# Graph attention with the exponential split into a row factor and a column factor

## The edit

The exponential of a sum is a product: exp(sl + sr - max) = exp(sl - ...) exp(sr - M), with M the highest column score of a batch and head. After the change no 112x112 matrix is made. Tokens lie on partitions throughout.

In a first phase, batch by batch, TensorE turns the input and makes both projections side by side in one 112x512 bank (two matmuls), ScalarE writes a hundredth of it and keeps the right half, and VectorE takes the leaky maximum, multiplies it with the attention vectors and sums over each head: 16 scores for each token. When eight batches are scored, their 64 columns are treated at once: a transpose, a maximum, a multiplication with the identity, a matmul with ones that spreads M to all partitions, five small VectorE operations and one exponential of 112x128 numbers.

In a second phase, pair by pair, the column factors weigh the right projection (112x512), one matmul with ones sums over the columns, and VectorE multiplies the sum with the row factor over the denominator. Four transposes, a copy and the output projection follow; the normalised input is added in the same accumulation, by matmuls of its transpose with the identity. The layer norm reads that bank directly, gamma and the reciprocal deviation go into two operations with a scalar column, and beta is added to x ahead of time by GpSimd. The normalised input of batches 4 to 15 is made by ScalarE instead of VectorE. The loops over pairs are written out.

The lines taken away are those of the class above and are not repeated:

```diff
...
     name = "L2_attn"
     H = 8
     HD = D // H
...
+    NH = NB // HALVES
+    PAIRS = NB // 2
     def weights(self, a, d):
+        self.wlr = a.load(rows(d["L2_attn_WlrT"]), 128, KD, 2 * D)
         self.wf = a.load(rows(d["L2_attn_WfT"]), 128, KD, D)
         self.gam = a.load(every(d["L2_attn_ln_gamma"], T), T, D)
         self.bet = a.load(every(d["L2_attn_ln_beta"], T), T, D)
+        self.att = a.load(every(d["L2_attn_att"], T), T, 2 * self.HD)
     def build(self, core, run):
...
         sb = run.sbuf
+        xT, fr = sb("xT", [128, NB, KD * T]), sb("fr", [T, NB, D])
+        lk, prod = sb("lk", [T, 2, 2 * D]), sb("prod", [T, 2, 2 * D])
...
         block = run.block
+        XT, F_, P2, NUM, CTX, OUT = 0, (1, 2), 3, 4, 5, (6, 7, 0)
+        by_head = lambda t: t.rearrange("p (h d) -> p h d", d=HD)
         @block.sync
         def _(sp):
...
         @block.gpsimd
         def _(pool):
             norm_pool(core, norm)
+            pool.wait_ge(run.arrived, run.loads)
+            for n in range(NB):
+                if n < U:
+                    pool.wait_ge(ve_x.sem, ve_x.at(n, "xn"))
+                else:
+                    pool.wait_ge(ac_n.sem, ac_n.at(n - U, "xn"))
+                nc.gpsimd.tensor_tensor(core.x[0:T, n, :], core.x[0:T, n, :], self.bet, ALU.add).then_inc(po_b.step("shift"), 1)
+            for c in range(PAIRS):
                 ln.pool(pool, ve_y, po, c)
             norm_pool(core, lead, 0, U)
         @block.vector
         def _(dve):
+            def front(n):
+                normed(core, core.y[0:T, n, :], n).then_inc(ve_x.step("xn"), 1)
+            def scored(n):
+                src = ps[0:T, F_[n % 2], :]
+                dve.wait_ge(pe_f.sem, pe_f.at(n, "f"))
+                dve.wait_ge(ac_r.sem, ac_r.at(n, "fr"))
+                nc.vector.tensor_tensor(lk[:, n % 2], src, lk[:, n % 2], ALU.max).then_inc(ve_s.step("leaky"), 1)
+                split = lambda t: t.rearrange("p (i h d) -> p i h d", i=2, h=H)
+                dve.wait_ge(ve_s.sem, ve_s.at(n, "leaky"))
+                if n >= 2:
+                    dve.wait_ge(ve_s.sem, ve_s.at(n - 2, "sum"))
+                nc.vector.tensor_tensor(split(prod[:, n % 2]), split(lk[:, n % 2]),
+                                        self.att.rearrange("p (i d) -> p i d", i=2).unsqueeze(2).to_broadcast([T, 2, H, HD]), ALU.mult).then_inc(ve_s.step("prod"), 1)
+                dve.wait_ge(ve_s.sem, ve_s.at(n, "prod"))
+                nc.vector.tensor_reduce(s[:, :, n, :], split(prod[:, n % 2]), AX.X, ALU.add).then_inc(ve_s.step("sum"), 1)
+            def half(i, f):
+                return s[:, i, f * NH:(f + 1) * NH, :].rearrange("p n h -> p (n h)")
+            def highest(f):
+                dve.wait_ge(pe_m.sem, pe_m.at(f, "maxT"))
+                nc.vector.tensor_reduce(top[:, f:f + 1], ps[0:NH * H, P2, 0:T], AX.X, ALU.max).then_inc(ve_t.step("top"), 1)
+                dve.wait_ge(ve_t.sem, ve_t.at(f, "top"))
+                nc.vector.tensor_scalar(diag[:, f], core.ident[0:NH * H, 0:NH * H], top[:, f:f + 1], None, ALU.mult).then_inc(ve_t.step("diag"), 1)
+            def exponents(f):
+                m, left = ps[0:T, P2, 128:128 + NH * H], half(0, f)
+                dve.wait_ge(pe_s.sem, pe_s.at(f, "spread"))
+                nc.vector.tensor_tensor(wa[:, f, 0], half(1, f), m, ALU.subtract).then_inc(ve_e.step("w"), 1)
+                nc.vector.tensor_tensor(mx[:, f], left, m, ALU.add).then_inc(ve_e.step("mx"), 1)
+                dve.wait_ge(ve_e.sem, ve_e.at(f, "mx"))
+                nc.vector.tensor_tensor(mx[:, f], left, mx[:, f], ALU.subtract).then_inc(ve_e.step("less"), 1)
+                dve.wait_ge(ve_e.sem, ve_e.at(f, "less"))
+                nc.vector.tensor_tensor(mx[:, f], mx[:, f], m, ALU.add).then_inc(ve_e.step("back"), 1)
+                dve.wait_ge(ve_e.sem, ve_e.at(f, "back"))
+                nc.vector.tensor_scalar(wa[:, f, 1], mx[:, f], -1.0, 1.0, ALU.max, ALU.min).then_inc(ve_e.step("held"), 1)
+            def shares(f):
+                dve.wait_ge(pe_d.sem, pe_d.at(f, "den"))
+                nc.vector.tensor_tensor(den[:, f], wa[:, f, 1], ps[0:T, P2, 256:256 + NH * H], ALU.mult).then_inc(ve_g.step("den"), 1)
+                dve.wait_ge(ve_g.sem, ve_g.at(f, "den"))
+                nc.vector.reciprocal(inv[:, f], den[:, f]).then_inc(ve_g.step("inv"), 1)
+                dve.wait_ge(ve_g.sem, ve_g.at(f, "inv"))
+                nc.vector.tensor_tensor(g[:, f], inv[:, f], wa[:, f, 1], ALU.mult).then_inc(ve_g.step("g"), 1)
+            def pair_of(t, c):
+                f, at = 2 * c // NH, 2 * c % NH * H
+                return t[:, f, at:at + 2 * H].unsqueeze(2).to_broadcast([T, 2 * H, HD])
+            def weighed(c):
+                f = 2 * c // NH
+                dve.wait_ge(ac_w.sem, ac_w.at(f, "exp"))
+                dve.wait_ge(ac_r.sem, ac_r.at(2 * c + 1, "fr"))
+                if c >= 2:
+                    dve.wait_ge(pe_n.sem, pe_n.at(c - 2, "num"))
+                nc.vector.tensor_tensor(by_head(wf[:, c % 2]), fr[:, 2 * c:2 * c + 2, :].rearrange("p n (h d) -> p (n h) d", d=HD),
+                                        pair_of(wa[:, :, 0], c), ALU.mult).then_inc(ve_w.step("weighed"), 1)
+            def contexts(c):
+                dve.wait_ge(pe_n.sem, pe_n.at(c, "num"))
+                dve.wait_ge(ve_g.sem, ve_g.at(2 * c // NH, "g"))
+                if c >= 2:
+                    dve.wait_ge(pe_c.sem, pe_c.at(c - 2, "ctxT"))
+                nc.vector.tensor_tensor(by_head(ctx[:, c % 2]), by_head(ps[0:T, NUM, :]), pair_of(g, c), ALU.mult).then_inc(ve_c.step("ctx"), 1)
+            def statistics(c):
+                bank = OUT[c % 3]
+                ln.vector(dve, ve_y, c, lambda u, q: ps[0:T, bank, u * D:(u + 1) * D], lambda u: dve.wait_ge(pe_o.sem, pe_o.at(c, "out")))
             def result(c):
+                bank = OUT[c % 3]
                 dve.wait_ge(po.sem, po.at(c, "lnrs"))
+                for u in range(2):
+                    nc.vector.scalar_tensor_tensor(out=yn[:, c % 2, u * D:(u + 1) * D], in0=ps[0:T, bank, u * D:(u + 1) * D], scalar=ln.mv[:, u, 0:1], in1=self.gam,
+                                                   op0=ALU.subtract, op1=ALU.mult).then_inc(ve_a.step("gain", u), 1)
+                for u in range(2):
+                    x = core.x[0:T, 2 * c + u, :]
+                    dve.wait_ge(ve_a.sem, ve_a.at(c, "gain", u))
+                    dve.wait_ge(po_b.sem, po_b.at(2 * c + u, "shift"))
+                    nc.vector.scalar_tensor_tensor(out=x, in0=yn[:, c % 2, u * D:(u + 1) * D], scalar=ln.rs[:, u:u + 1], in1=x,
+                                                   op0=ALU.mult, op1=ALU.add).then_inc(ve_a.step("out", u), 1)
+                for u in range(2):
+                    dve.wait_ge(ve_a.sem, ve_a.at(c, "out", u))
+                    row_stats(core, dve, 2 * c + u).then_inc(ve_a.step("stats", u), 1)
+            for n in range(U):
+                front(n)
             norm_vector(core, dve, norm)
+            normed_rest(core, dve, norm)
+            nc.vector.scalar_tensor_tensor(out=nmr[:, :], in0=core.mean[:, :], scalar=-1.0, in1=core.rstd[:, :],
+                                           op0=ALU.mult, op1=ALU.mult).then_inc(ve_n.step("nmr"), 1)
             dve.wait_ge(run.arrived, run.loads)
+            for n in range(NB):
+                scored(n)
+                if n == NH + 1:
+                    highest(0)
+                if n == NH + 3:
+                    exponents(0)
+                if n == NH + 5:
+                    shares(0)
+            weighed(0)
+            for c in range(PAIRS + 2):
+                if c < PAIRS:
+                    contexts(c)
+                if c + 1 < PAIRS:
+                    weighed(c + 1)
+                if c == 0:
+                    highest(1)
+                if c == 1:
+                    exponents(1)
+                if c == 2:
+                    shares(1)
+                if 0 <= c - 2:
+                    result(c - 2)
+                if c - 2 == U // 2 - 1:
+                    dve.wait_ge(ve_a.sem, ve_a.at(U // 2 - 1, "stats", 1))
+                    norm_vector(core, dve, lead, 0, U)
+                if 0 <= c - 1 < PAIRS:
+                    statistics(c - 1)
         @block.scalar
         def _(act):
+            def front(n):
+                if n == U:
+                    act.wait_ge(ve_n.sem, ve_n.at(0, "nmr"))
+                nc.scalar.activation(core.y[0:T, n, :], core.x[0:T, n, :], ACT.Identity, bias=nmr[:, n:n + 1], scale=core.rstd[:, n:n + 1]).then_inc(ac_n.step("xn"), 1)
+            def turned(n):
+                act.wait_ge(pe_x.sem, pe_x.at(n, "xT"))
+                nc.scalar.copy(xT[:, n], ps[:, XT, 0:KD * T]).then_inc(ac_x.step("xT"), 1)
+            def right(n):
+                act.wait_ge(pe_f.sem, pe_f.at(n, "f"))
+                if n >= 2:
+                    act.wait_ge(ve_s.sem, ve_s.at(n - 2, "prod"))
```

(210 more changed lines are left out.)

88 lines of the change are left out of this document (1 added, 87 removed).

## What the kernel has to compute

```python
def _L2_attn_ref(h, Wl, Wr, att_l, att_r, Wf, ln_gamma, ln_beta):
    b, n, d = h.shape                      # 16, 112, 256 as the kernel runs it; H = 8, HD = 32
    fl = (h @ Wl.T).reshape(b, n, H, HD).transpose(0, 2, 1, 3)
    fr = (h @ Wr.T).reshape(b, n, H, HD).transpose(0, 2, 1, 3)
    sl = jnp.einsum('bhnd,d->bhn', _leaky(fl), att_l[0])      # _leaky: x if x > 0 else 0.01 x
    sr = jnp.einsum('bhnd,d->bhn', _leaky(fr), att_r[0])
    score = sl[:, :, :, None] + sr[:, :, None, :]
    p = jax.nn.softmax(score, axis=-1)
    ctx = jnp.einsum('bhnm,bhmd->bhnd', p, fr)
    y = h + ctx.transpose(0, 2, 1, 3).reshape(b, n, d) @ Wf.T
    mu = jnp.mean(y, axis=-1, keepdims=True)
    var = jnp.mean(jnp.square(y - mu), axis=-1, keepdims=True)
    return (y - mu) * jax.lax.rsqrt(var + LN_EPS) * ln_gamma + ln_beta

x = x + _L2_attn_ref(_layernorm(x, axis=-1), ...)
```

## Baseline

| | before |
|---|---|
| time, median of 3 runs | 3893.63 us (3890.02 to 3894.23) |
| the profiled execution | 3904.57 us, its span 3902.7 us |
| PE busy, of the span | 3322.4 us (85%) |
| VectorE (DVE) busy | 1870.6 us (48%) |
| ScalarE (ACT) busy | 1269.8 us (33%) |
| GpSimd (POOL) busy | 878.4 us (23%) |

### Profiler output for the unedited kernel

One profiled execution on the slowest core, in us unless ns is written; L12 is line 12 of the kernel. 1 busy time (PEld: TensorE's weight loads), 2 busy tenths in 40 slices (PEclk: granted clock), 3 DMA queues, 4 the chain that ended last, 5 costly groups with the idle time before them and its releaser, 6 DMA issues. The chain is left out here.

```text
span 3902.7 us, 80779 instructions
## 1 busy us (share of the span) xinstructions
PE 3322.4 (85%) x32728; PEld 2307.6 (59%) x32728; DVE 1870.6 (48%) x4648; ACT 1269.8 (33%) x2494; POOL 878.4 (23%) x703
## 2 busy tenths in 40 slices
PE   7886999999977758888565899869997899999988
PEld 2333455455666754656454555549997885566656
DVE  7886433432233434332466666643333662355543
ACT  1222222222222322311132555522221552344433
POOL 1001322422000000414301777722111210103000
PEclk9888999999988969979787999979999999999999
DMA  4212000000133010524500111048887200100000
GB/s 149 66 54 75 9 10 14 8 8 7 40 51 23 9 44 15 158 72 135 168 0 20 32 31 27 17 151 327 330 330 252 88 2 17 46 18 18 9 6 14
DMA packets 158870, 277.75 MB, mean 71 GB/s; under 512 B 67777, under 2 KB 129144, under 8 KB 149221
## 3 DMA queue, kind: packets, MB, share of 16 engines
q1 hardware_dynamic: 151076, 252.91, 21.0%
q0 software_dynamic: 7488, 20.46, 1.6%
HBM read 244.85 MB, written 28.48 MB: 70 GB/s over the span
## 5 line engine op out<-in xcount | busy, mean ns | idle before, releaser
L2581 PE MATMUL ps<-L_ffn_xsT,arena 128*128 128x128 f32 x2584 | 313.5, 281 | 32.7 <-DVE L_ffn_xsT L2397 17.5
L2581 PEld LDWEIGHTS ps<-L_ffn_xsT,arena 128*128 128x128 f32 x2584 | 304.8, 197 | 37.5 <-DVE L_ffn_xsT L2397 20.6
L161 POOL TENSOR_TENSOR rstd<-nsc,mhalf 112x4 f32<-112x4 f32 (+1 forms) x24 | 40.2, 1674 | 1089.2 <-DVE nsc L154 1088.2
L793 POOL TENSOR_TENSOR L_xattn_rn<-L_xattn_ss,mhalf 125x16 f32<-125x16 f32 (+1 forms) x64 | 185.5, 2899 | 324.8 <-DVE L_xattn_ss L847 324.8
L3229 POOL TENSOR_TENSOR L_xattn_pT<-L_xattn_pT,L_xattn_keep 125x678 int32<-125x678 int32 x128 | 190.3, 1508 | 73.8 <-ACT L_xattn_pT L3484 73.8
L686 PE MATMUL ps<-L_attn_prod,arena 128*32 128x448 f32 (+31 forms) x672 | 157.4, 538 | 44.5 <-DVE L_attn_prod L508 44.5
L2489 ACT ACTIVATE L_ffn_silu<-ps,arena 128x128 f32<-128x128 f32 x280 | 102.8, 367 | 269.6 <-PE ps L2581 253.8
L961 PE MATMUL ps<-arena,L_xattn_cT 128*125 128x512 f32 x384 | 170.4, 596 | 4.3 <-DVE L_xattn_unit L840 4.3
L2406 DVE SCALAR_TENSOR_TENSOR L_ffn_hT<-ps,arena,L_ffn_silu 128x128 f32<-128x128 f32 x280 | 98.1, 351 | 154.7 <-ACT L_ffn_silu L2489 154.7
L508 DVE TENSOR_TENSOR L_attn_prod<-arena,L_attn_k 128x448 f32<-128x448 f32 (+10 forms) x336 | 160.7, 551 | 2.3 <-PE ps L686 2.3
L976 PE MATMUL ps<-L_xattn_unit,L_xattn_cn 125*128 125x512 f32 x336 | 159.2, 634 | 0.0
(11 more groups left out here) (567 smaller groups left out, 7087.6 us busy)
## 6 DMA issues: line engine op xcount, KB each, us to landing
arena<-in_L_ffn_up SPq DMA_DIRECT2D x35, 2056.0 KB, 8.0
arena<-in_L_ffn_down SPq DMA_DIRECT2D x35, 1152.0 KB, 8.6
L_xattn_ctxT<-in_ctxT SPq DMA_DIRECT2D x48, 375.0 KB, 3.4
arena<-in_L_ffn_up SPq DMA_DIRECT2D x43, 384.0 KB
L_attn_a<-L_attn_skew SPq DMA_DIRECT2D x16, 784.0 KB, 5.6
L_xattn_ctx<-in_ctx SPq DMA_DIRECT2D x30, 375.0 KB
L_xattn_mask<-in_mask SPq DMA_DIRECT2D x32, 164.1 KB, 8.6
L_attn_skew<-arena SPq DMA_DIRECT2D x16, 287.0 KB, 2.3
```

The lines of the kernel that those rows point to most:

```text
L793: nc.gpsimd.tensor_tensor(rn[0:r, i], ss[0:r, i], core.mhalf[0:r, 0:H], ALU.pow).then_inc(po_r.step("root", i), 1)
L2581: ins = nc.tensor.matmul(ps[:, 2 + b % 4, half * TS:(half + 1) * TS], self.up(i % WU, k, half * HM + m), xsT[:, i % 2, k], start=(k == 0), ...
```

## Timing with the edit

Run time went down by 2.8%.

| | before | after |
|---|---|---|
| time, median of 4 runs | 3893.75 us (3890.02 to 3894.23) | 3787.20 us (3778.03 to 3789.72) |
| ratio, 95% interval | | 0.9724 (0.9707 to 0.9741) |
| the profiled execution, its span | 3904.57 us, 3902.7 us | 3787.09 us, 3785.3 us |
| the changed stage, first VectorE operation of it to first of the next | 197.7 us | 97.6 us |
| from there to the end | 1769.3 us | 1770.9 us |

The account below looks back on a forecast made before the run. VectorE was taken to bound the stage: 33 us first phase, 42 second, 6 until the first score, 8 treatments, 6 filling and draining, 7 waits, together 102 us. With 93 us taken as the gain, it predicted 3801 us, 3786 to 3824.

Parts of the forecast that it names:

- VectorE's order sets the pace, with waits for TensorE's round trips: Changed stage, kernel before: VectorE, busy 29.3 of 40 us, bounds it, with waits such as 17.5 us before adding the projection.
- The change takes away the five passes over 112x896 numbers: Old stage, each batch: five passes go, four of them VectorE's at about 1.08 us each, and 16 transposes of a pair.
- The sum of the new stage: Whole changed stage after the change: estimated pieces add up to 102 us, 95 less than before, taken as 93 less.
- Until the first score: Start of the new stage, before the first score is made: estimated at 6 us.
- The first phase, with the first treatment of 64 columns: New stage: three VectorE operations a batch, 2.1 us, times 16 is 33 us; both 64-column treatments together 8 us with stalls.
- The second phase, with the second treatment, filling and draining: New stage: VectorE 5.3 us a pair, times 8 is 42 us; both treatments together 8 us; filling and draining 6 us.
- the 7 us for waits not foreseen: New stage: an allowance of some 7 us for waits not foreseen, included in the 102 us.
- the slow case: New first phase without overlap: VectorE 2.1, ScalarE 1.5 and TensorE 2 us in turn, 90 us for 16 batches.
- nothing overlaps and TensorE runs slow: New stage: 90 us for 16 batches, 96 for 8 pairs of 12 us, 8 at the ends; stage 194 us, time 3890.
- held back from it for the clock: New stage: gain taken as 93 us, not 95, as a TensorE clock below mid-stage's 0.79 may make some waits longer.

## Review

### Why the prediction was right, and where only its sum was

**The main cause.** The stage fell from 197.7 to 97.6 us because two things came together: VectorE lost its passes over the 112x112 score matrices, and the order in which the rewrite works leaves it few waits (18.9 us idle instead of 67.7). Neither alone did it in the kernels that were run. With all four passes cut to 8 of 112 columns in the old loop the stage took 178.7 us, 19 less than before; the new kernel with four such passes put back took 158.2 us, 39.5 less; the new kernel with each pair finished before the next begins in its second phase, and no pass put back, took 163.7 us, 34 less. Counted in one direction, the 100.1 us are 19.0 for the passes (197.7 to 178.7), 15.0 for the rest of the rewrite (to 163.7) and 66.1 for the order of the second phase (to 97.6); counted from the other end the passes are worth 60.6, so no part has a price of its own. The rewrite also takes work from TensorE (124.6 to 76.5 us in the stage) and ScalarE (61.2 to 29.9), and no run tells how much of the order's gain rests on that.

**"VectorE's order sets the pace, with waits for TensorE's round trips".** Half right for the kernel before: the waits set the pace more than VectorE's work did. The prediction named 17.5 us of waits for the output projection; VectorE stood idle for 67.7 us of the stage, 46.2 of them for the projections of the pair after, which TensorE begins only behind the output projection and the right projection of the pairs before, and whose input ScalarE copies behind a table load. Two passes, the maximum and the subtraction, lay wholly inside waits: cut to 8 of 112 columns, they left the stage at 197.9 us, with 25.7 us less work for VectorE, and the wait for the output projection grew from 17.5 to 34.4 us. For the new kernel the sentence holds: VectorE is busy 19.1 of 19.6 us of the steady part, and 67.1 us more work for it lengthened the stage by 60.6.

**"The change takes away the five passes over 112x896 numbers".** This describes the change and would have been a bad sum: four VectorE passes of about 1.08 us for 16 batches are 69 us, and in the old loop 53 us of them, taken away, were worth 19. The prediction was right because it did not subtract them; it added up the new stage from its own operations.

**The sum of the new stage, 102 us.** Measured 97.6. The total was closer than its terms, and that is partly luck. Until the first score, 6 us were estimated and 6.7 measured. The first phase, with the first treatment of 64 columns, was put at 33 and 4 us and took 40.6: the three operations of a batch took 2.05 us in the steady state as estimated (2.1), but VectorE waited 1.9 and 1.7 us for ScalarE after the exponential. The second phase, with the second treatment, filling and draining, was put at 42, 4 and 6 us and took 50.3. Its steady pair took 4.67 us and not 5.3, since operations that follow one another without a wait overlap a little (two of 112x256 at 478 ns each span 0.87 us), which is 5 us over eight pairs; the treatment, filling and draining took some 3 us more than estimated. Without the 7 us for waits not foreseen the sum is 95; 2.6 of the 7 were needed.

**TensorE's part was mis-sized, without effect on the time.** The projections of one batch were put at 2 us, and only in the slow case; their four matmuls of 512 columns took 1.94 us at the high level (granted clock 1.00), so in the first phase TensorE (busy 33.4 of 40.6 us) is nearly as busy as VectorE (35.7).

**The other side, "nothing overlaps and TensorE runs slow", 12 us a pair.** It did not happen, but it was priced too low: in the new kernel with the pairs of the second phase one after the other a pair took 13.9 to 16.0 us, one of them 15.1 at a granted clock of 0.61. The Trainium skill, TensorE: Matmul & The Clock Gate, section Loop structure matters more than you think, says "Whether your matmuls stay warm is determined by your loop nest". The traces agree: the same matmuls ran at a granted clock of 1.00 in the steady part of the overlapped order and at a mean of 0.61 in the plain one.

**14 us between forecast and measurement (3801 and 3787.2 us).** The sum of the stage was 4.4 us too long, and 2.7 us were held back from it for the clock (95.7 less, taken as 93), which stood at 1.00 in the steady part. The other 6 us (106.5 in the medians against 100.1 in the stage) lie outside the stage. The kernel before took 3884.2 and 3895.2 us in two further executions, and its loop over experts 147.4 us in one profiled execution and 128.9 to 129.1 in others with the same loads, so they are no more than its executions differ by; no run attributes them to the change. As the measured time lies 1.2 us above the low end of the range, 3786 us, and one of the four executions, 3778.03 us, below it, that it came out inside was partly luck.

**Left open.** What the addition of the input by TensorE, the normalisation on ScalarE and the addition of beta on GpSimd are worth singly was not tried, nor the old loop with TensorE's operations in another order, nor the first phase in data order.

### What to carry to other kernels

Before pricing work that a change removes from the busiest engine, ask of each pass whether it lies in the loop or inside a wait of that engine: here 53 us of removed work gave 19 us in the old loop, and 67 us of the same kind of work cost 61 us where the engine hardly waits. This rewrite was better summed up from its own rows (its operations, then filling and draining) than by subtracting what it deletes. And the order counts as much as the work: the same instructions took 97.6 us with the next pair's work placed between a result and its use, and 163.7 us with the second phase in data order.

### What the runs showed of the hardware

A wait that goes can come back through TensorE's clock. Without the table loads of 1.28 us in ScalarE's loop VectorE waited 12.7 us less at one place and 10.1 us more at another, as the output projection's matmuls, 390 ns mean before, took 580 ns. In the pairs shown the granted clock was 0.50 while they ran, and 1.00 in the kernel before; TensorE had idled 5.4 us ahead of the transposes in both.

VectorE was held up by GpSimd's additions of beta. Multiplying two tensors in SBUF, 112x512, takes 0.69 us alone. Beside an addition of 112x256 (0.73 us) it took 1.23 and 1.26 us where nearly the whole addition was still to come, 0.95 and 0.96 us where it was nearly half done, and 0.69 to 0.70 us where 0.15 us of it were left. The maximum ahead of it, which reads one tensor from PSUM, was not longer (0.68 us beside nearly a whole addition). The timeline of the kernel after, with two products that were held up and one that was alone:

```profile
1926.78 0.73 POOL L2873 TENSOR_TENSOR x<-x,arena 112x256 f32<-112x256 f32 x1 [1.90 <-ACT y L3006]
1926.79 1.26 DVE L2892 TENSOR_TENSOR L_attn_prod<-L_attn_lk,arena 112x512 f32<-112x512 f32 x1
...
1929.41 0.69 DVE L2892 TENSOR_TENSOR L_attn_prod<-L_attn_lk,arena 112x512 f32<-112x512 f32 x1
...
1933.18 0.73 POOL L2873 TENSOR_TENSOR x<-x,arena 112x256 f32<-112x256 f32 x1 [1.84 <-ACT y L3006]
...
1933.50 0.95 DVE L2892 TENSOR_TENSOR L_attn_prod<-L_attn_lk,arena 112x512 f32<-112x512 f32 x1
```

The mean over the 16 products is 795 ns against 0.69 us, some 1.7 us in all. The Trainium skill, SBUF — State Buffer, section SBUF: two separate sides, says that VectorE and GpSimd share a pair of ports, which a VectorE operation with two SBUF inputs needs when it meets a GpSimd operation that reads SBUF, and that whichever starts first keeps the pair for its whole instruction while the other is blocked. The trace agrees to within 0.15 us: all four held products end 0.54 to 0.55 us after the addition, where one that is alone takes 0.69.
